# Slots' node lists by one-hot products on TensorE, and the ends of two graph layers as chunked stages

### What does this kernel compute?

```python
x = x + L0_gnn(layernorm(x), ...)
x = x + L0_ffn(layernorm(x))          # 8 experts, the two best of each row
x = x + L1_gnn(layernorm(x), ...)
x = x + L1_ffn(layernorm(x), ...)
x = x + L2_gnn(layernorm(x), ...)
x = x + L2_ffn(layernorm(x))                     # 8 experts, the two best of each row
x = x + L3_gnn(layernorm(x), ...)
x = x + L3_ffn(layernorm(x))

def L1_gnn(feat, W1, W2, b, src, dst):
    t1 = feat @ W1
    msg = t1[src] + feat[src] * feat[dst] @ W2
    agg = segment_sum(msg / sqrt(out_deg[src] * out_deg[dst]), dst)
    embed = where(in_cnt > 0, t1 + agg, 0) + b
    embed = leaky_relu(embed, 0.01)
    return embed / maximum(norm(embed, axis=1), 1e-12)

def L2_gnn(node_features, ...):
    ...                               # agg: softmax-weighted sum of V[src] per node and head
    msgs = where(deg > 0, agg, V)
    x = msgs @ Wo + bo + node_features
    return (x - mean(x)) / sqrt(var(x) + 1e-05) * gamma + beta
```

### Which lines change?

In `route` the scatters, the list in DRAM and its reading back are gone. VectorE makes one-hot tiles of each slot number's high part (68 columns) and low part (128 columns), in BF16, and multiplies the first by the node's lane and by its tile number; 50 products on TensorE, accumulated in PSUM, give lane and tile number for all slots, and VectorE makes the node numbers of them. The end of the second layer's graph becomes one stage over five chunks of five tiles: mixing, transposes and products tile by tile with rings of buffers, eviction with the flag and the bias in one instruction, squares with an accumulated sum, and the root by chunk. GpSimd does the scatters beside it. The end of the third layer's graph becomes one such stage too; `v` and `X` are loaded in chunks, GpSimd multiplies `v` by its flag and adds `bo` to `XH` and `beta` to `X`; TensorE and ScalarE turn and multiply tile by tile as in the stage of the second layer, with two products a tile for four, and ScalarE takes the root of each chunk's variance.

```diff
+CHUNK = 5
+CHUNKS = NT // CHUNK
...
+            highs = tiles * SLOTS // 128
...
+            hot_low = r.sb("hot_low", [NP, 2, NT, 128], BF16)
+            hot_high = r.sb("hot_high", [NP, 2, NT, highs], BF16)
+            node_of = r.sb("node_of", [NP, 2, NT, 2, highs], BF16)
...
+                for c in range(2):
+                    pe.wait_ge(marked, c + 1)
+                    for t in range(NT):
+                        last = nc.tensor.matmul(nodes_ps[:].rearrange("p q k -> p (q k)"), hot_low[:, c, t, :],
+                                                node_of[:, c, t].rearrange("p q k -> p (q k)"),
+                                                start=(c == 0 and t == 0), stop=(c == 1 and t == NT - 1))
+                last.then_inc(listed, 1)
...
-                dve.sem_inc(placed, 1)
+                own(ts(high[:], place[:], 7, None, ALU.arith_shift_right))
+                own(nc.vector.tensor_copy(highf[:], high[:]))
+                own(nc.vector.scalar_tensor_tensor(out=lowf[:], in0=highf[:], scalar=-128.0, in1=placef[:],
+                                                   op0=ALU.mult, op1=ALU.add))
+                low_shape, high_shape = (NP, NT, 128), (NP, NT, highs)
+                for c in range(2):
+                    own.fire(tt(hot_high[:, c], bc(highf[:, c, :].unsqueeze(2), high_shape),
+                                bc(lanes[:, 0:highs].unsqueeze(1), high_shape), ALU.is_equal))
+                    own(tt(hot_low[:, c], bc(lowf[:, c, :].unsqueeze(2), low_shape),
+                           bc(lanes[:].unsqueeze(1), low_shape), ALU.is_equal))
+                    own.fire(ts(node_of[:, c, :, 1, :], hot_high[:, c], self.lane[0:NP, 0:1], None, ALU.mult))
+                    own(tt(node_of[:, c, :, 0, :], hot_high[:, c],
+                           bc(self.lo_values[0:NP, :].unsqueeze(2), high_shape), ALU.mult))
+                    dve.sem_inc(marked, 1)
                 own(nc.vector.tensor_reduce(last_begun[:], begun[:], AX.X, ALU.add))
                 own(ts(tile_expert[:], last_begun[:], -1.0, None, ALU.add))
-
-            @block.gpsimd
-            def _(pool):
-                pool.wait_ge(blanked, 16)
-                pool.wait_ge(placed, 1)
-                pool.sem_inc(started, 1)
-                for c in range(2):
-                    for t in range(NT):
-                        pool.indirect_dma_start(
-                            ids, bass.IndirectOffsetOnAxis(ap=place[:, c, t:t + 1], axis=0),
-                            self.number[:, t:t + 1], None).then_inc(listed, 16)
-                pool.wait_ge(listed, 16 * 2 * NT)
-
-    def expert_tiles(self, name, tiles, tile_expert, rows, ids, answers, w1, b1, w2, b2, scale, shift, aside):
+                dve.wait_ge(listed, 1)
+                own(ts(nodes_by_tile[:], nodes_ps[:, 0, :], float(NP), None, ALU.mult))
+                own(tt(all_nodes[:], nodes_by_tile[:], nodes_ps[:, 1, :], ALU.add))
...
-                sp.dma_start(all_nodes[:], ids_v).then_inc(all_in, 16)
...
-                act.wait_ge(all_in, 16)
...
-            stack, r = self.stage("L1g_mix")
...
-            self.transpose_rows("L1g_turn0", total, self.XT)
-            self.transpose_rows("L1g_turn1", nodes, mixed_t)
...
-            self.project("L1g_proj", [
-                ([(self.XT, w1[:]), (mixed_t, w2[:])], None, [(slice(0, D), lambda t: total[:, t, :], lambda ap: ap)])],
-                aside=lambda pool, r: self.scatter_gate(pool, r, self.by_gate.cols - GATE_LAST, self.by_gate.cols))
...
+                @block.gpsimd
+                def _(pool):
+                    prepare, some = self.scatter_gate(pool, r, self.by_gate.cols - GATE_LAST, self.by_gate.cols)
+                    prepare()
+                    some(0, GATE_LAST)
 
                 @block.vector
                 def _(dve):
                     own = InOrder(dve, own_dve)
+                    tt, stt = nc.vector.tensor_tensor, nc.vector.scalar_tensor_tensor
+                    shape = (NP, CHUNK, D)
+
+                    def mix(c):
+                        at = slice(CHUNK * c, CHUNK * (c + 1))
+                        own(tt(nodes[:, at, :], sums[:, at, 0:D], bc(self.isout[:, at].unsqueeze(2), shape), ALU.mult))
+                        tt(total[:, at, :], self.XH[:, at, :], nodes[:, at, :], ALU.add).then_inc(mixed, 1)
+                        tt(sums[:, at, 0:D], self.XH[:, at, :], nodes[:, at, :], ALU.mult).then_inc(mixed, 1)
+
+                    own.fire(nc.vector.tensor_scalar_min(has[:], sums[:, :, D], 1.0))
+                    mix(0)
+                    mix(1)
+                    dve.wait_ge(loaded, 48)
+                    for c in range(CHUNKS):
+                        here, at = range(CHUNK * c, CHUNK * (c + 1)), slice(CHUNK * c, CHUNK * (c + 1))
+                        for t in here:
+                            dve.wait_ge(projected, t + 1)
+                            stt(out=total[:, t, :], in0=ps[t % 4][:, 0:D], scalar=has[:, t:t + 1], in1=b[:],
+                                op0=ALU.mult, op1=ALU.add).then_inc(evicted, 1)
+                        leaked = []
+                        for t in here:
+                            dve.wait_ge(evicted, t + 1)
+                            leaked.append(own.fire(stt(out=total[:, t, :], in0=total[:, t, :], scalar=0.01,
+                                                       in1=total[:, t, :], op0=ALU.mult, op1=ALU.max)))
+                        for t in here:
+                            own.since(leaked[t - CHUNK * c])
+                            own.fire(stt(out=nodes[:, t, :], in0=total[:, t, :], scalar=1.0, in1=total[:, t, :],
+                                         op0=ALU.mult, op1=ALU.mult, accum_out=square[:, t:t + 1]))
+                        own.join()
+                        dve.sem_inc(square_ready, 1)
+                        if c + 2 < CHUNKS:
+                            mix(c + 2)
+                        dve.wait_ge(root_ready, c + 1)
+                        own(nc.vector.tensor_scalar_max(norm[:, at], root[:, at], 1e-12))
+                        own(nc.vector.reciprocal(norm[:, at], norm[:, at]))
+                        for t in here:
+                            own.fire(stt(out=self.X[:, t, :], in0=total[:, t, :], scalar=norm[:, t:t + 1],
+                                         in1=self.X[:, t, :], op0=ALU.mult, op1=ALU.add))
+
+                @block.tensor
+                def _(pe):
+                    def turn(t):
+                        pe.wait_ge(mixed, 2 * (t // CHUNK + 1))
+                        if t >= 2:
+                            pe.wait_ge(copied, t - 1)
+                        for j in range(2 * KC):
+                            src, k = (total, sums)[j // KC], j % KC
+                            last = nc.tensor.transpose(tp[t % 2][:, NP * j:NP * (j + 1)], src[:, t, 128 * k:128 * (k + 1)],
+                                                       self.ident[0:NP, 0:NP])
+                        last.then_inc(turned, 1)
+
+                    def multiply(t):
+                        pe.wait_ge(copied, t + 1)
+                        if t >= 4:
+                            pe.wait_ge(evicted, t - 3)
+                        for j in range(2 * KC):
+                            w, k = (w1, w2)[j // KC], j % KC
+                            last = nc.tensor.matmul(ps[t % 4][:, 0:D], both_t[t % 4][:, j, :], w[:, k, :],
+                                                    start=(j == 0), stop=(j == 2 * KC - 1))
+                        last.then_inc(projected, 1)
+
+                    for t in range(NT):
+                        turn(t)
+                        if t == 2:
+                            pe.wait_ge(loaded, 48)
+                        if t >= 2:
+                            multiply(t - 2)
+                    multiply(NT - 2)
+                    multiply(NT - 1)
 
                 @block.scalar
                 def _(act):
+                    for t in range(NT):
+                        act.wait_ge(turned, t + 1)
+                        if t >= 4:
+                            act.wait_ge(projected, t - 3)
+                        nc.scalar.copy(both_t[t % 4][:].rearrange("p j n -> p (j n)"), tp[t % 2][:, 0:2 * KC * NP]).then_inc(copied, 1)
+                        for c in range(CHUNKS):
+                            if t == min(CHUNK * c + 7, NT - 1):
+                                at = slice(CHUNK * c, CHUNK * (c + 1))
+                                act.wait_ge(square_ready, c + 1)
+                                nc.scalar.activation(root[:, at], square[:, at], ACT.Sqrt).then_inc(root_ready, 1)
...
-            stack, r = self.stage("L2g_mean")
...
-            self.transpose_rows("L2g_turn", mean, XT)
...
-            self.project("L2g_out", [([(XT, wo[:])], bo[:], [(slice(0, D), lambda t: mean[:, t, :], lambda ap: ap)])])
...
-            self.add_normalised("L2g_add", mean, A["L2_gnn_gamma"], A["L2_gnn_beta"])
...
```

(193 more changed lines are left out.)

30 lines of the change are left out of this document (8 added, 22 removed).

### What does the profiler show before the change?

The page is one execution under the profiler, slowest core; times in us unless marked ns, Lnnn a source line. Parts: engine busy times, 40 slices in busy tenths (PEclk is TensorE's granted clock), DMA queues, the critical chain, the costliest instruction groups (busy, mean ns, idle before and its releaser), DMA issues. The chain is left out here.

```text
span 6574.1 us, 74488 instructions
## 1 busy us (share of the span) xinstructions
PE 4153.8 (63%) x19721; PEld 3180.9 (48%) x19721; DVE 3486.5 (53%) x9357; ACT 1778.9 (27%) x5559; POOL 3137.6 (48%) x2996
## 2 busy tenths in 40 slices
PE   3534664196388844439955788842499535888765
PEld 3323442175267634437743455522388413665554
DVE  7435667111588744652236888845011136888833
ACT  2013554021111011111104777721123102322211
POOL 0327773476477724756713555401677304555400
PEclk9986777598566665559976878765799767999877
DMA  2115441165355500111114656610466434555400
GB/s 79 52 38 132 127 129 50 38 202 159 92 145 144 139 11 13 20 13 36 25 53 143 187 172 184 172 49 21 116 203 203 122 74 127 150 142 143 106 11 25
DMA packets 445765, 665.14 MB, mean 101 GB/s; under 512 B 177436, under 2 KB 323458, under 8 KB 443069
## 3 DMA queue, kind: packets, MB, share of 16 engines
q0 software_dynamic: 154096, 354.45, 21.9%
q1 hardware_dynamic: 270464, 287.84, 14.4%
q10 hardware_dynamic: 20800, 18.09, 1.0%
HBM read 598.34 MB, written 61.67 MB: 100 GB/s over the span
## 5 line engine op out<-in xcount | busy, mean ns | idle before, releaser
L1939 POOL DMA_INDIRECT L2g_edges_other<-L2g_table,L2g_edges_picks x416 | 396.4, 953 | 553.3 <-PE L2g_edges_sum_ps L2104 232.7
L1939 POOL DMA_INDIRECT L3g_edges_other<-L3g_table,L3g_edges_picks x416 | 427.9, 1029 | 438.8 <-PE L3g_edges_sum_ps L2104 176.7
L1617 POOL DMA_INDIRECT L1g_edges_other<-L1g_rows,L1g_edges_picks x416 | 434.5, 1045 | 197.0 <-issue 108.5
L1939 POOL DMA_INDIRECT L0g_edges_other<-L0g_other,L0g_edges_picks x416 | 428.2, 1029 | 156.1 <-issue 114.3
L2039 ACT ACTIVATE L2g_edges_other<-L2g_edges_other 128x64 f32<-128x64 f32 x1664 | 402.3, 333 | 0.1
L1683 PE MATMUL L1g_edges_sum_ps<-L1g_edges_other,L1g_edges_hot 128*125 128x257 f32 x832 | 340.6, 571 | 86.0 <-DMA L1g_edges_other<-L1g_rows,L1g_edges_picks 72.6
L984 POOL DMA_INDIRECT L1f_gat_edges_other<-L1f_gat_other,L1f_gat_edges_record x256 | 249.6, 975 | 210.2 <-DMA L1f_gat_edges_record<-gate_records 129.2
L2104 PE MATMUL L2g_edges_sum_ps<-L2g_edges_other,L2g_edges_hot 128*125 128x260 f32 x832 | 334.5, 533 | 15.0 <-ACT L2g_edges_other L2039 7.3
L2104 PE MATMUL L0g_edges_sum_ps<-L0g_edges_other,L0g_edges_hot 128*125 128x264 f32 x832 | 292.3, 495 | 55.2 <-DVE all_XT L2275 36.7
L2104 PE MATMUL L3g_edges_sum_ps<-L3g_edges_other,L3g_edges_hot 128*125 128x272 f32 x832 | 277.7, 464 | 36.3 <-DVE all_XT L2275 22.6
L2039 ACT ACTIVATE L0g_edges_other<-L0g_edges_other 128x64 f32<-128x64 f32 x1248 | 299.2, 333 | 0.1
(11 more groups left out here) (931 smaller groups left out, 10398.6 us busy)
## 6 DMA issues: line engine op xcount, KB each, us to landing
L2f_experts_tiles_w1s<-in_L_ffn_W SPq DMA_DIRECT2D x34, 1024.0 KB
L2f_experts_tiles_w2s<-in_L_ffn_W SPq DMA_DIRECT2D x34, 1024.0 KB
L0f_experts_tiles_w1s<-in_L_ffn_W SPq DMA_DIRECT2D x34, 512.0 KB, 5.1
L0f_experts_tiles_w2s<-in_L_ffn_W SPq DMA_DIRECT2D x34, 512.0 KB, 4.4
L2g_edges_kinds<-to_dst_types SPq DMA_DIRECT2D x26, 512.0 KB
L0g_edges_hot_t<-to_dst_local_rows SPq DMA_DIRECT2D x13, 1000.0 KB
L2g_edges_hot_t<-to_dst_local_rows SPq DMA_DIRECT2D x26, 500.0 KB
L3g_edges_hot_t<-to_src_local_rows SPq DMA_DIRECT2D x26, 500.0 KB
```

What stands on the lines that cost most here:

```text
L1617: pool.indirect_dma_start(other[h][:, k, 0:width], None, table, bass.IndirectOffsetOnAxis(ap=picks[h][:, k:k + 1], axis=0)).then_inc(gathe ...
L1939: pool.indirect_dma_start(other[h][:, k, 0:rows_w], None, table, bass.IndirectOffsetOnAxis(ap=picks[h][:, k:k + 1], axis=0)).then_inc(gath ...
```

### What were the times without the change?

| | before |
|---|---|
| time, median of 3 executions | 6572.72 us (6568.17 to 6574.39) |
| the profiled execution | 6575.88 us, its span 6574.1 us |
| busy in the span: PE, DVE, ACT, POOL | 63%, 53%, 27%, 48% |
| first route up to the first expert tile, 1195.0 to 1319.6 us: busy PE, DVE, ACT, POOL | 4.5, 14.7, 1.1, 65.5 us |
| end of the second layer's graph, 2312 to 2470 us | 59.6, 69.6, 22.5, 35.1 us |
| end of the third layer's graph, 4320 to 4476 us | 34.1, 80.7, 10.5, 0.0 us |
| second route up to the first expert tile, 4566 to 4690 us | 7.4, 11.9, 3.7, 67.1 us |

### What was expected?

It took the changed code in all four stretches as chains alone between barriers, whose shortening shortens the kernel: 6572.7 - 124 - 67 - 70 = 6312, with something for a slower TensorE clock 6320 us, range 6275 to 6385.

### Did it help?

The edit saved 4.0% of the run time.

The kernel takes 6304.0 us (6293.4 to 6319.2), the kernel before 6570.6 us on the same chip: a ratio of 0.9596, interval 0.9584 to 0.9608. The profiled execution took 6305.27 us, its span is 6303.3 us.

What follows compares the result with a forecast made beforehand.

Steps and rivals of the forecast that it cites:

- The routes: Both routed layers, slot numbers to first node numbers: one-hot route about 30 us against 92.7, saving 62 us each, 124 together.
- The second layer's end: End of second layer's graph: 150 us become 82, 62 of VectorE passes plus 20 allowed; 67 us saved.
- The third layer's end: End of third layer's graph: 149 us become 78, about 56 of VectorE work plus 22 allowed; 70 us saved.
- a condition: Third layer's end: if GpSimd's fifteen chunk operations slow VectorE or run at half rate, the stage gives back 20 us.
- a slower TensorE clock: Interleaved products in the chunked ends: something added for a slower clock, taking the sum from 6312 to 6320 us.
- The time given for a slower kernel: Comparisons five times slower, each route about 20 us longer, chunked ends serialised to old lengths: about 6615 us; slower, chance 0.02.

### Why was the prediction right, and which term was not?

The prediction was 6320 us (6275 to 6385) and the kernel took 6304.0, faster as forecast. The main cause of the gain is that four chains which ran alone between barriers became shorter: they account for 244.8 of the 270.8 us between the two traces. One-hot products in place of scatters, landing and reading back give 154 us with the routes alone (6413.2 for 6566.9), 130 of them in the two stretches; adding the second layer's chunked end gives 69 us more (6343.8); the third layer's end is worth about 43, the rest.

The routes. The prediction said 62 us each: about 18 us of VectorE passes and 12 for products, barrier and the rest in place of 92.7. Both stretches lost 65 us: in the first the passes took 16.8 us and what follows them 9.8. The comparisons cost what their elements cost elsewhere (3.49 us for 3,200). The kernel with the routes alone gained 24 us more than the two stretches. The traces show 17 us in the unchanged tile loop of the first routed step, where TensorE's waits for weights fell from 38 us to 16; but with the whole change, and the same route, they are 34 us, so the cause is not settled.

The second layer's end. The prediction counted 62 us of VectorE passes and allowed 20 for filling and hand-offs, 82 in all; the stage took 75.1 us, with 61.4 us of VectorE busy from its start to its end. The allowance was 6 us too large, as VectorE waits for TensorE just 12.0 us, 7.5 of them in the first chunk. GpSimd issued its 35 scatters beside it, and VectorE's instructions kept their length.

The third layer's end is the term that was mis-sized: 78 us were predicted, 70 us less, and it took 108.6 us, 40 us less. The work of 56 us was sized rightly: with the loads done ahead and GpSimd's operations cut to one column the stage took 66.8 us, 57.8 of them VectorE's work and 9 waits. The 22 us allowed for loads, GpSimd and waits were 51 us instead: those 9, mostly for TensorE, and 42 from two causes. One, 19.6 us, is VectorE waiting for the first two chunks of `v`. The first arrives 8.4 us after the stage has begun, the second 15 us later, behind the weights, three vectors and a chunk of `X` on the same queue; later ones, in turn with `X`, land some 11 us apart. The other is GpSimd: VectorE's busy time is 80.0 us for 57.8, 22 us more. With the loads done ahead, where the two engines meet more, GpSimd's whole operations cost the stage 28.9 us (95.7 for 66.8). An instruction of VectorE with both operands in SBUF that meets one of GpSimd's waits for its end, so that 0.48 us become up to 3.1, and GpSimd waits in turn, 4.15 us for 2.88. That this can cost 20 us stood in the prediction as a condition, but not in its sum; it held. With the multiplications and additions on VectorE itself the stage took 103.0 us for 108.6, so the help saved nothing.

The Trainium skill, page "SBUF — State Buffer", section "Who interferes with whom", states this rule: an exclusive lock on a shared port pair, for which a VectorE instruction with two SBUF inputs contends with a GpSimd instruction that reads SBUF, and one in a two-port mode contends with GpSimd too. The trace agrees on both sides: instructions with two operands in SBUF waited, evictions with one operand in PSUM did not (three in 1.07 us while GpSimd was in its 4.15 us), nor did statistics of one operand (five in 1.72 us beside GpSimd's 2.33). A `tensor_scalar` of five elements, with one operand, waited too (2.89 us for 0.17); whether it was in such a mode no run shows.

So the total came closer than its parts, and that is partly luck: 30 us lost in the third layer's end were made up by 14 us more in the other three stretches and by some 22 us outside them, in code that the change doesn't touch. In the two traces 16 us of this are the third layer's edge loop, which took 996 and 983 us in two executions of the kernel before and 980 to 1,008 in six kernels with the new routes. The 8 us added for a slower TensorE clock found no use: the mean granted clock of the two graph ends was 0.91 and 0.66 of full speed, for 0.68 and 0.62 before. The time given for a slower kernel, 6615 us, doesn't follow from its own terms: passes at five times 17.7 us, with the 12, make 100.5, which is 8 us and not 20 above 92.7 for each route, and 6589 us in all.

### What carries over to other kernels?

A chain of small transfers between two barriers (scatter, land, read back) can be replaced by comparisons and products if their elements, at the rate of passes already in the trace, cost less than its stretch. Work handed from VectorE to GpSimd was no help here, because the two met with operands in SBUF: price each such meeting at a whole instruction of the other engine, however short one's own is. In a chunked stage, set the arrival of the chunks beside the work of a chunk before an allowance is written down.

### What did the runs show of the hardware?

VectorE and GpSimd take turns by whole instructions: an operation of 0.48 us became one of up to 3.1 us, and with the loads done ahead five of them took 13.91 us for 2.07. GpSimd's scatters, which compute nothing on SBUF tiles, left VectorE's instructions at their length (five adds with operands in SBUF took 2.07 us beside them, and as much after the last of them), and themselves took up to 1.69 us, where they took 0.96 to 1.02 in the kernel before.
